# Four transposes placed between the product passes of a projection instead of in a row

## What was changed

In the steady projection the first product pass of the gate is followed by the first transpose of group g + 2, the second by the second; the linear part's first and second passes are followed by the third and fourth. The waits of the transposes go with the first of them, the signal with the last. The own groups keep their order, and the last two groups have nothing left to transpose.

```diff
+            def transpose_tile(g, t):
+                if t == 0:
+                    wait_normed(pe, g + 1)
+
+                    wait(pe, low_done, g + 1 - turned_ring)
+                done = pe.transpose(ps_zt[g % turned_ring][:, t * P:(t + 1) * P], zn[g % zn_ring][:, t],
+                                    const["identity"][:])
+                if t == GT - 1:
+                    done.then_inc(transposed, 1)
+
             def transpose(g):
-                wait_normed(pe, g + 1)
-                bank = ps_zt[g % turned_ring]
-
-                wait(pe, low_done, g + 1 - turned_ring)
                 for t in range(GT):
-                    last = pe.transpose(bank[:, t * P:(t + 1) * P], zn[g % zn_ring][:, t], const["identity"][:])
-                last.then_inc(transposed, 1)
-
-            def product(g, output, bank):
+                    transpose_tile(g, t)
+
+            def product(g, output, bank, tile=None):
...
                 pe.matmul(bank[:], w_low, zt_high[g % zt_ring][:], start=True, stop=False)
+                if tile is not None:
+                    transpose_tile(g + LOW_AHEAD, tile)
                 pe.matmul(bank[:], w_high, zt_low[g % zt_ring][:], start=False, stop=False)
+                if tile is not None:
+                    transpose_tile(g + LOW_AHEAD, tile + 1)
                 return pe.matmul(bank[:], w_high, zt_high[g % zt_ring][:], start=False, stop=True)
...
-                product(g, OF_B.index("Wgb"), gate_bank(g)).then_inc(gate_multiplied, 1)
+                turns = g + LOW_AHEAD < groups
+                product(g, OF_B.index("Wgb"), gate_bank(g), 0 if turns else None).then_inc(gate_multiplied, 1)
                 wait_linear_read(max(g + 1 - lin_ring, GROUPS_OWN if first_after else 0))
-                product(g, OF_B.index("Wb"), lin_bank(g)).then_inc(linear_multiplied, 1)
+                product(g, OF_B.index("Wb"), lin_bank(g), 2 if turns else None).then_inc(linear_multiplied, 1)
...
             for g in range(1, groups):
-                if g + LOW_AHEAD < groups:
-                    transpose(g + LOW_AHEAD)
                 if g < GROUPS_OWN:
+                    if g + LOW_AHEAD < groups:
+                        transpose(g + LOW_AHEAD)
                     multiply_own(g)
                 else:
                     multiply(g)
```

## The program it belongs to

```python
z_n = _layernorm(z, norm_g, norm_b)                 # z: 384 x 384 x 128
a = _linear(z_n, Wa, ba) * sigmoid(_linear(z_n, Wga, bga))
b = _linear(z_n, Wb, bb) * sigmoid(_linear(z_n, Wgb, bgb))
x = einsum('bijd,bjkd->bikd', a, b)
x = _layernorm(x, normo_g, normo_b)
x = z + _linear(x, Wo, bo) * sigmoid(_linear(z_n, Wgo, bgo))
...
# then layer 1: gated linear maps of x, a row sum, an output projection, a layer norm
```

## The kernel as it stood

| | |
|---|---|
| time, median of 3 | 1068.99 us (1068.69 to 1069.05) |
| profiled execution, span of its slowest core (core 2) | 1088.2 us |
| spans of the 8 cores in it | 1067.1 to 1088.2 us |
| TensorE busy (matmul) | 991.5 us, 91% |
| ScalarE busy | 787.3 us, 72% |
| VectorE busy | 758.4 us, 70% |
| GpSimd busy | 725.8 us, 67% |
| the transposes in `project`, 1152 of them | 276 ns mean |
| product passes of 512 columns, 6 x 252 | 387 to 476 ns mean |

### One profiled run, no edit

The page is one execution under the profiler, slowest core; times in us unless marked ns, Lnnn a source line. Parts: engine busy times, 40 slices in busy tenths (PEclk is TensorE's granted clock), DMA queues, the critical chain, the costliest instruction groups (busy, mean ns, idle before and its releaser), DMA issues. The chain is left out here.

```text
span 1088.2 us, 19553 instructions; the slowest of 8 cores (1067.1 to 1088.2 us)
## 1 busy us (share of the span) xinstructions
PE 991.5 (91%) x5506; PEld 789.0 (73%) x5506; DVE 758.4 (70%) x2082; ACT 787.3 (72%) x1699; POOL 725.8 (67%) x773
## 2 busy tenths in 40 slices
PE   7999999999999999999999977778777769999993
PEld 6999998888888888888888864444444438888882
DVE  7766666999999999999999832222222246788887
ACT  3677777999999999999999972222222225788886
POOL 4766663898899888998889961322222235688885
PEclk9788888999999999999999998999999989999997
DMA  9667676999999999999999869999999955155422
GB/s 254 186 183 171 182 177 177 254 290 293 281 284 280 319 267 288 285 287 301 281 281 291 256 224 279 338 320 339 326 336 330 328 175 188 60 170 157 156 100 116
DMA packets 75226, 266.89 MB, mean 245 GB/s; under 512 B 7025, under 2 KB 25970, under 8 KB 66034
## 3 DMA queue, kind: packets, MB, share of 16 engines
q1 hardware_dynamic: 75122, 265.65, 80.3%
HBM read 171.25 MB, written 94.37 MB: 244 GB/s over the span
## 5 line engine op out<-in xcount | busy, mean ns | idle before, releaser
L676 POOL TENSOR_TENSOR gated_b<-linear,gate 128x512 f32<-128x512 f32 x192 | 248.1, 1292 | 109.6 <-ACT linear L619 78.2
L472 DVE TENSOR_TENSOR zt_low<-ps_zt,zt_high 128x512 fp32r<-128x512 f32 x288 | 198.0, 688 | 55.1 <-ACT zt_high L607 55.1
L439 DVE BATCH_NORM_STATS2 stats<-incoming 128x6 f32<-128x256 f32 x576 | 224.8, 426 | 5.5 <-DMA incoming<-z_all 5.5
L659 POOL TENSOR_TENSOR zn<-incoming,rstd 128x384 f32<-128x384 f32 x252 | 205.1, 829 | 0.0
L910 PE MATMUL ps_x<-incoming,a_then_x 128*48 128x384 f32 x768 | 145.5, 513 | 61.3 <-DMA incoming<-b_scratch 61.0
L613 ACT ACTIVATE gate<-ps_gate,bgb_col 128x512 f32<-128x512 f32 x267 | 185.3, 694 | 8.9 <-PE ps_gate L734 5.1
L607 ACT ACTIVATE zt_high<-ps_zt 128x512 fp32r<-128x512 f32 x288 | 174.4, 606 | 4.8 <-PE ps_zt L726 0.4
L886 POOL TENSOR_TENSOR square_sum<-square_sum,x_square 128x384 f32<-128x384 f32 x64 | 64.6, 1009 | 167.7 <-ACT x_square L872 167.6
L726 PE MATMUL ps_zt<-identity,zn 128*128 128x128 f32 x1152 | 175.7, 276 | 0.4 <-POOL zn L670 0.4
L726 PEld LDWEIGHTS ps_zt<-identity,zn 128*128 128x128 f32 x1152 | 146.6, 143 | 37.0 <-POOL zn L670 0.6
L867 ACT ACTIVATE x_out<-ps_x 128x384 f32<-128x384 f32 x64 | 31.4, 491 | 175.6 <-PE ps_x L910 175.6
(11 more groups left out here) (169 smaller groups left out, 2020.5 us busy)
## 6 DMA issues: line engine op xcount, KB each, us to landing
incoming<-z_all SPq DMA_DIRECT2D x144, 512.0 KB, 10.7
b_scratch<-gated_b SPq DMA_DIRECT2D x71, 1024.0 KB, 7.8
incoming<-b_scratch SPq DMA_DIRECT2D x122, 576.0 KB, 14.4
gate_scratch<-own_gates SPq DMA_DIRECT2D x36, 256.0 KB, 3.9
fgate<-gate_scratch SPq DMA_DIRECT2D x12, 768.0 KB, 7.4
fz<-z_rows SPq DMA_DIRECT2D x12, 768.0 KB, 9.0
out<-result SPq DMA_DIRECT2D x11, 768.0 KB, 3.8
incoming<-b_scratch SPq DMA_DIRECT2D x6, 504.0 KB, 9.1
```

What stands on the lines that cost most here:

```text
L439: dve.bn_stats(stats[s % STATS_RING][:, ((g % STATS_G) * GT + t) // 2, :], z_tiles(g)[:, t:t + 2].rearrange("p t c -> p c t")).then_inc(me ...
L472: dve.tensor_tensor(zt_low[g % zt_ring][:], ps_zt[g % turned_ring][:], zt_high[g % zt_ring][:].bitcast(F32), ALU.subtract).then_inc(low_do ...
L659: pool.tensor_tensor(zn[g % zn_ring][:, NORM_ACT:GT], z_tiles(g)[:, NORM_ACT:GT], scale, ALU.mult)\
L676: pool.tensor_tensor(to, linear[of_pool(g) % linear_slots][:], gate[g % gate_slots][:], ALU.mult)\
```

## Timing with the edit

Run time went up by 1.6%.

The changed kernel takes 1086.38 us (median) against 1068.84 us of the kernel before beside it: ratio 1.0159, 95% interval 1.0145 to 1.0174, so 1.6% slower. One of the changed kernel's four executions took 1155.98 us, in a slower state of the chip in which four cores had a mean granted clock of 0.84 to 0.87, and the ratio leaves it out. The forecast was 1075 us, range 1064 to 1086: the right side, but a third of the loss, with the measured time just outside the range.

A forecast was written before the change was run, and what follows sets the result against it. TensorE was taken to set the steady projection's pace, its own cost unchanged; gating stalls of 28 x 0.3 = 8 us, partly absorbed to 6 us, were added to the kernel before, giving 1075 us, range 1064 to 1086.

The forecast's parts named there:

- TensorE pays the same in either order: TensorE, steady projection: six passes at 0.23 us plus four transposes at 0.11 us, 1.82 us per group, nothing gained or lost.
- the gating would hold up the fourth pass: VectorE's gating, with 1.1 us to spare before the fourth pass needing its bank, moves some 1.4 us later and stalls it.
- one stall of 0.3 us in nine groups: At the fourth pass, one group in nine stalls about 0.3 us: 28 x 0.3 = 8 us over the 252 groups.
- the two other gatings of the nine: In groups without factor steps VectorE has 0.3 us less to do, so the fourth pass's stall should nearly vanish.
- the discount: The 8 us of stalls at the fourth pass were taken as partly absorbed, leaving 6 us.
- the spare time from one gating: Gating ends at 402.92, the fourth pass needing its bank starts at 404.04: 1.1 us to spare.
- The way to a faster kernel that the prediction named: Transposes behind long passes hide their loads, next product after 0.06 us: 4 x 0.05 us off each group, about 1050 us; faster 0.15.

## Review

### Why the prediction was right in direction and wrong in size

**The cause.** The change slows the kernel because it makes the last of a group's four transposes start about 1.6 us later against the gate's first pass (1.4 us against the fourth pass). From the last transpose hang ScalarE's high part and VectorE's low part, and behind the low part, in VectorE's queue, the statistics and every third group the gating that frees a linear PSUM bank. That gating now ends after the moment when TensorE wants the bank. TensorE's weight loads idle 15.4 us there, and the pitch of the steady projection goes from 1.830 to 1.891 us, 15.2 us of the 17.5 us lost. With VectorE's statistics taken over a quarter of the channels, and TensorE's new order untouched, the pitch fell to 1.834 us, while the same cut left the kernel before at 1.830 us.

**That TensorE pays the same in either order: right.** The prediction priced six passes at 0.23 us and four transposes at 0.11 us, in a row or apart. Groups without a wait take 1.84 us after the change, against 1.83 us before; with the transposes between the passes but early the whole pitch was 1.838 us. The Trainium skill ("TensorE: Matmul & The Clock Gate", section "Architectural detail: the array is 16× 32×32, not 1× 128×128") says that TensorE can pull a weight load ahead of a matmul in flight. The trace agrees, for one load: each starts with the instruction ahead of its own or about 0.1 us after it. A pass follows a transpose after 0.11 to 0.14 us and a transpose follows a pass after 0.23 us, the same in a row and between passes. The section "Back-to-back issue gap" of that page of the Trainium skill gives about 81 ns per matmul of 128 columns in a stream of loads and matmuls; these fp32 transposes are 0.11 us apart in a row, and the measurement decides.

**That the gating would hold up the fourth pass: right.** This chain was named in full, and it is the one that binds: from a last transpose at 407.99 us over both parts, statistics and gating to the fourth pass's weight load at 411.34 us there is hardly a gap. The section "Architectural detail: the array is 16× 32×32, not 1× 128×128" of the Trainium skill says that VectorE works its queue strictly in order; the trace agrees, since the gating waits its turn behind 0.76 us of statistics.

**The step that failed: how often and how much.** The prediction took one stall of 0.3 us in nine groups, 8 us in all, let the two other gatings of the nine nearly go free, and took 2 us off as absorbed. By the distances between weight loads, the three gatings in nine groups hold TensorE up by 0.39, 0.17 and 0.05 us; less what the next loads catch up, nine groups take 0.54 us longer, 28 times 0.54 = 15.1 us. So the one stall was close in size, and the loss missed lies in the other two and in the discount. The second gating was called nearly free because no factor step stands ahead of it in its own group; but the factor steps of the group before had made VectorE late already, and its low part starts 0.16 us after the high part is there. And hardly anything was absorbed: 0.54 of 0.61 us remained. TensorE has no slack of its own to catch up with: in the kernel before it was busy for 100.00 of 100 us. Each stall also delays the next transposes, from which the next gating hangs; this is argued from the order of the waits, and no run isolates it. The prediction had read the spare time from one gating, as if chains started afresh each time; here the chain closes on itself.

**What was not seen: a second wait as close.** With VectorE's gating moved right behind the low part the pitch fell only to 1.869 us. The wait on the gating was gone, but TensorE now waited 10.6 us for the low part itself, where the kernel before waited 1.4 us. The prediction mentioned the low part only as a link of the chain to the gating. Both waits come from one thing, late transposes ahead of a VectorE that is busy nine tenths of the time: with the shorter statistics both were gone at once.

**Lateness and alternation taken apart.** The four transposes in a row, but behind the fifth pass, gave a pitch of 1.945 us, with 42.1 us of idle weight loads on the gating instead of 15.4 us. Placed one by one between passes, but done by the fourth pass, they gave 1.838 us and no wait from 200 to 600 us. The way to a faster kernel that the prediction named, loads hidden behind long passes, did not show: a transpose still started 0.23 us behind a pass, and the pass behind it no earlier than 0.11 us after the transpose, where that way needed 0.06 us. Its size was too large as well: with ScalarE busy for 98.9 of 100 us, an estimate is that at most 1% of the steady projection, some 5 us, could have come off, and not 19 us.

### What to carry to other kernels

Before moving work later on the engine that sets the pace, follow what hangs from it round to the next thing that engine waits for, through the queues of the other engines with all that stands in them, and over a whole cycle of their work (here nine groups), not one sample. If the chain closes on the pacing engine, a stall in each round adds up in full. If a wait is removed, look for the next one behind it: here the bank and the low part were both short, and only less work in the shared queue freed both.

### What the runs showed of the hardware that was not expected

Pairs of cores sometimes ran TensorE at a lower granted clock for about 150 us while others in the same execution did not. Windows of the kernel before, core 2 and then core 7 (PE, PEld, DVE, ACT, POOL, granted clock, DMA):

```profile
80.00:120.00 40.00, 40.00 (x199) 37.27 (x198) 26.02 (x76) 29.27 (x61) 26.37 (x33) 0.81 0.73 184
```

```profile
80.00:120.00 40.00, 40.00 (x227) 37.07 (x226) 28.98 (x86) 32.43 (x68) 30.91 (x40) 1.00 0.66 190
```

On both cores TensorE was busy throughout, and core 2 got through 199 instead of 227 instructions. Nor is 0.81 a mixture of full and half clock (2.4 and 1.2 GHz): each 10 us of core 2 looked at between 80 and 150 us shows it, so it is held.

```profile
80.00:90.00 10.00, 10.00 (x51) 9.39 (x50) 6.14 (x17) 7.11 (x16) 8.53 (x11) 0.81 0.87 193
140.00:150.00 10.00, 10.00 (x50) 9.26 (x49) 6.56 (x19) 7.08 (x15) 6.42 (x9) 0.81 0.51 110
```

Cores 0 to 5 showed 0.81 from 40 to 160 us, cores 6 and 7 of the same die as 4 and 5 showed 1.00. Core 2 came to the steady projection 17.5 us later than core 7 (185.6 against 168.1 us at the first `ps_lin` pass's load), as much as the whole effect studied here, so times alone could not have told the experiments apart. From 200 to 600 us all cores of this execution were back at full clock, with TensorE busy without a gap. In the changed kernel's profile the same level came after the steady projection, 0.81 from 680 to 800 us on core 1 against 0.99 on core 2. Why it takes some pairs and not others, and when, stays open.
